# Values of the cross attention computed during the self attention, two groups at a time, and kept in device memory

### What does this kernel compute?

```python
q = (query @ Wq).reshape(nb, q_len, H, D).transpose(0, 2, 1, 3)
k = (key @ Wk).reshape(nb, q_len, KVH, D).transpose(0, 2, 1, 3)
v = (value @ Wv).reshape(nb, q_len, KVH, D).transpose(0, 2, 1, 3)
...
q = q * cos + _rotate_half(q) * sin
k = k * cos + _rotate_half(k) * sin
...
attn = jax.nn.softmax(scores, axis=-1)
x = jnp.einsum('bhqk,bhkd->bhqd', attn, v)
x = x.transpose(0, 2, 1, 3).reshape(nb, q_len, H * D)
return x @ Wo
```

### What was edited?

The values of all eight groups are computed between the blocks of the self attention, in 16 units of 24 passes: each unit makes 256 rows of the context times the value weights of two groups (256 columns). The result has tokens on partitions, so no transposes follow. ScalarE copies it to a stage, the DMA queue writes it to device memory, and each step of the cross attention loads its values from there. For this the context is loaded and split at the start; the second half of it lies in the place of x's second half, and is copied by DMA to its own place before that is written. Without values, a step has five projections in place of six; their third one goes to a third bank, both turned probabilities share one, and the order on all engines is new. The low part of the values moves from VectorE to GpSimd.

```diff
+            def context_values(u):
+                f, v = divmod(u, 4)
+                hf = v // 2
+                if v == 0:
+                    pe.wait_ge(vg_lo, f + 1)
+                if u in (0, 2):
+                    pe.wait_ge(ctx_lo, NK * (hf + 1))
+                if u:
+                    pe.wait_ge(vg_out, u)
+                w = [vg_hi[:, :, :, :], vg_low[:, f % 2, :, :, :]]
+                for t in range(2):
+                    for k in range(NK):
+                        m = passes(PJ[1][:, t * QT:(t + 1) * QT], [h[:, k, tok(v % 2 * 2 + t)] for h in ctx[hf]],
+                                   [h[:, :, k, :] for h in w], k == 0, k == NK - 1)
+                m.then_inc(vg_mm, 1)
...
+        units_early = {1: 0, 2: 2, 5: 6, 7: 9, 11: 14}
+        units_late = {1: 1, 2: 3, 3: 4, 4: 5, 5: 7, 6: 8, 7: 10, 8: 11, 9: 12, 10: 13, 11: 15}
+        pair_splits = {3: 1, 6: 2, 9: 3}
...
+        def bank2(n):
+            return (PJ[0], PJ[1], TR[1], PJ[0], PJ[1])[n]
+        def prob_bank(i, c):
+            return TR[c] if i == STEPS2 - 1 and not isinstance(i, Step) else TR[0]
...
+            for c in range(2):
+                sp.dma_start(ctx_raw[c], ctxT_in[c]).then_inc(ctx_ld[c], 16)
             sp.wait_ge(w_lo, NPROJ)
-            load_qkv(sp, 1)
-            sp.wait_ge(w_lo, 2 * NPROJ)
-            sp.dma_start(cT_raw[:, :, :], ctxT_in[0]).then_inc(ctx_ld[0], 16)
-            sp.wait_ge(ctx_lo, NK)
-            sp.dma_start(cT_raw[:, :, :], ctxT_in[1]).then_inc(ctx_ld[1], 16)
+            load_pair(sp, 0)
+            load_pair(sp, 1)
+            for u in range(4 * GP):
+                f, v = divmod(u, 4)
+                hf, t = v // 2, v % 2 * 2
+                sp.wait_ge(vg_out, u + 1)
+                for i in range(2):
+                    sp.dma_start(v_store[2 * f + i][hf][:, t:t + 2, :], stage[u % 2][:, :, i, :]).then_inc(vg_kept[u % 2], 16)
+                if v == 3 and f + 2 < GP:
+                    load_pair(sp, f + 2)
...
TensorE, a step of the cross attention:
-                for n in range(4):
-                    projection(n)
-                if not first:
-                    turn_probs2(i - 1, 0)
-                    turn_probs2(i - 1, 1)
-                projection(4)
+                projection(0)
+                projection(1)
+                if not first:
+                    turn_probs2(i - 1, 0)
+                projection(2)
+                if not first:
+                    turn_probs2(i - 1, 1)
+                projection(3)
                 if not first:
                     attend2(i - 1, 0)
                     attend2(i - 1, 1)
-                projection(5)
+                projection(4)
                 if not first:
-                    projected(0)
                     attend2(i - 1, 2)
                     attend2(i - 1, 3)
-                    projected(1)
-                    projected(2)
-                turn_values2(i)
-                if not first:
-                    projected(3)
+                    for t in range(NO):
+                        project_out2(i - 1, t)
                 scores2(i, first)
...
ScalarE, self attention:
+            def keep_context_values(u):
+                act.wait_ge(vg_mm, u + 1)
+                if u >= 2:
+                    act.wait_ge(vg_kept[u % 2], 32 * (u // 2))
+                nc.scalar.activation(stage[u % 2][:, :, :, :], PJ[1][:, :].rearrange("p (t i d) -> p t i d", t=2, i=2),
+                                     ACT.Copy).then_inc(vg_out, 1)
...
GpSimd, self attention:
-                if n == B + 1:
+                if n == 0:
                     context_lo(0)
-            context_lo(1)
+                    pair_lo(0)
+                    context_lo(1)
...
VectorE, mask_and_shift: the loops over c joined
-                for c in range(2):
                     dve.wait_ge(a2.score_free, count(SC2 * i + c + 1))
                     nc.vector.tensor_reduce(mx[:, 0, c, :], ...
-                for c in range(2):
                     dve.wait_ge(a2.s_self, count(4 * i + c + 1))
```

More of the change, by code:

```diff
@@ L47 @@
 NPROJ, NROPE, NPAIR = 2 + J, 1 + J, 3
+GP = G // 2
 VW = P - 2 * D1
-SC2, TR2 = 2, 3
+SC2 = 2
 NO, NOU = 4, 2
@@ L112, in build @@
         x = sb(common, "x", [P, NT, D])
-        xT = [sb(common, f"xT{h}", [P, NK, TOK], F32R) for h in "hl"]
+        xT_hi = sb(common, "xTh", [P, NK, TOK], F32R)
+        with ExitStack() as below:
+            ctx_raw1 = sb(below, "ctx_raw1", [P, NK, TOK])[:, :, HT:]
+        xT = [xT_hi, sb(common, "xTl", [P, NK, TOK], F32R)]
         const = sb(common, "const", [P, NCONST])
+        with ExitStack() as below:
+            vg_low = sb(below, "vg_low", [P, 2, 2, NK, P], F32R)
         wq_raw, wo_raw = (sb(common, n, [P, 4, D]) for n in ("wq_raw", "wo_raw"))
-        wk_raw, wv_raw = (sb(common, n, [P, NK, P]) for n in ("wk_raw", "wv_raw"))
+        wk_raw = sb(common, "wk_raw", [P, NK, P])
         wq = [sb(common, f"wq{h}", [P, 4, D], F32R) for h in "hl"]
@@ L126, in build @@
         xn = sb(common, "xn", [P, 2, D])
-        vT2 = xn[:, 0, :]
-        c0T = [sb(common, f"c0T{h}", [P, NK, HT], F32R) for h in "hl"]
+        c0T_hi = sb(common, "c0Th", [P, NK, HT], F32R)
+        with ExitStack() as below:
+            ctx_raw0 = sb(below, "ctx_raw0", [P, NK, HT])
+        c0T = [c0T_hi, sb(common, "c0Tl", [P, NK, HT], F32R)]
         mx = sb(common, "mx", [P, 2, 2, G])
@@ L151, in build @@
             o1 = [sb(early, f"o1{h}", [P, J, P], F32R) for h in "hl"]
+            wv_raw = sb(early, "wv_raw", [P, NK, P])
+            stage = [sb(early, f"stage{i}", [P, 2, 2, P]) for i in range(2)]
+            wv = [sb(early, f"wv{h}", [P, NK, P], F32R) for h in "hl"]
+            vg_hi = sb(early, "vg_hi", [P, 2, NK, P], F32R)
+        vT1 = wv_raw[:, :, :].rearrange("p b (e t) -> p b e t", e=2)
         s1 = [s1_0[:, :, :, :]] + [wo_raw[:, 2 * i:2 * i + 2, :].rearrange("p c (g k) -> p c g k", g=G) for i in range(2)]
         with late:
-            cos2, sin2 = sb(late, "cos2", [P, TOK]), sb(late, "sin2", [P, TOK])
-            cT = [c0T, [sb(late, f"c1T{h}", [P, NK, HT], F32R) for h in "hl"]]
+            c1T = [sb(late, f"c1T{h}", [P, NK, HT], F32R) for h in "hl"]
             cap2 = sb(late, "cap2", [P, B, T], BF16)
@@ L165, in build @@
             pT2 = [[sb(late, f"pT2{h}{i}", [P, 2, 2, P], F32R) for h in "hl"] for i in range(2)]
-        cT_raw = wq_raw
+            v_raw = [sb(late, f"v_raw{i}", [P, HB // 2, P]) for i in range(2)]
+            sb(late, "apart", [P, 480])
+            cos2, sin2 = sb(late, "cos2", [P, TOK]), sb(late, "sin2", [P, TOK])
+        ctx = [c0T, [v[:, :, HT:] for v in xT]]
+        ctx_raw = [ctx_raw0[:, :, :], ctx_raw1]
+        cT = [c0T, c1T]
+        vg_raw = [wq_raw[:, 2 * i:2 * i + 2, :].rearrange("p i (k d) -> p i k d", k=NK) for i in range(2)]
+        v_store = nc.dram_tensor("v_store", (G, 2, P, HB // 2, P), F32).ap()
         xn_last = wo_raw
@@ L209, in build @@
         rope_late = sem("rope_late")
-        ctx_hi, ctx_lo = sem("ctx_hi"), sem("ctx_lo")
+        ctx_hi, ctx_lo, ctx_kept = sem("ctx_hi"), sem("ctx_lo"), sem("ctx_kept")
+        vg_split, vg_lo, vg_mm, vg_out = (sem(n) for n in ("vg_split", "vg_lo", "vg_mm", "vg_out"))
+        vg_ld, vg_kept, v_ld = sems("vg_ld", 2), sems("vg_kept", 2), sems("v_ld", 2)
+        v_hi, v_lo = sem("v_hi"), sem("v_lo")
         pos_self, row_T, table = sem("pos_self"), sem("row_T"), sem("table")
@@ L234, in quarter, with place @@
             return slice(s * QT, (s + 1) * QT)
+        def place(n):
+            return tok(n % 4 if n < NT else n - NT)
         def half(hf):
@@ L273, in norm_bank @@
         def norm_bank(n):
-            return TR[0] if 4 <= n < 2 * NT - 2 else TR[n % 2]
+            return TR[0] if n >= 4 else TR[n % 2]
+        def prob_bank(i, c):
+            return TR[c] if i == STEPS2 - 1 and not isinstance(i, Step) else TR[0]
+        def bank2(n):
+            return (PJ[0], PJ[1], TR[1], PJ[0], PJ[1])[n]
         def one_out(bank):
@@ L330, in _ @@
             sp.dma_start(wo_raw[:, 1, :], wo_in[1][:, 1, :]).then_inc(wo_ld, 16)
[L331 to L337, removed]
+            with sp.Fori(1, G) as w:
+                sp.wait_ge(w_lo, 5 * w + 6)
+                load_kq(sp, w + 1)
+                sp.wait_ge(v_lo, 2 * w - 1)
+                load_values(sp, w, 0)
+                sp.wait_ge(wo_lo, 4 * w + 4)
+                load_wo(sp, w + 1)
+                sp.wait_ge(v_lo, 2 * w)
+                load_values(sp, w, 1)
+            sp.wait_ge(w_lo, 5 * G + 6)
             sp.dma_start(qw_i8.bitcast(I32), qw_in).then_inc(ffn_ld[0], 16)
@@ L380, in project1 @@
                         t = passes(bank1(s, u)[:, e * QT:(e + 1) * QT], [h[n][:, k, :] for h in w_pieces],
-                                   [h[:, k, quarter(s)] for h in xT], k == 0, k == NK - 1)
+                                   [h[:, k, quarter(s % 2)] for h in xT], k == 0, k == NK - 1)
```

(112 more changed lines are left out.)

128 lines of the change are left out of this document (72 added, 56 removed).

### What does the profiler show before the change?

The page is one execution under the profiler, slowest core; times in us unless marked ns, Lnnn a source line. Parts: engine busy times, 40 slices in busy tenths (PEclk is TensorE's granted clock), DMA queues, the critical chain, the costliest instruction groups (busy, mean ns, idle before and its releaser), DMA issues.

```text
span 809.7 us, 14039 instructions
## 1 busy us (share of the span) xinstructions
PE 725.3 (90%) x5024; PEld 586.5 (72%) x5024; DVE 582.4 (72%) x920; ACT 363.2 (45%) x934; POOL 536.0 (66%) x491
## 2 busy tenths in 40 slices
PE   5768998679599999999999999999999999999584
PEld 4658896567477777878777787877778778777451
DVE  5685668875486867668686766868676686868887
ACT  4587787663243434344343534433353443334332
POOL 3675767876586659558675955867595586756246
PEclk9898999989799999999999999999999999999796
DMA  8000000013042010201101020120102010000002
GB/s 319 2 1 2 1 2 14 26 66 117 6 138 71 10 53 0 78 0 52 66 12 52 0 78 0 52 68 10 52 0 78 0 52 13 0 26 1 1 24 81
DMA packets 9518, 32.80 MB, mean 41 GB/s; under 512 B 1296, under 2 KB 1424, under 8 KB 7056
## 3 DMA queue, kind: packets, MB, share of 16 engines
q1 hardware_dynamic: 9104, 31.37, 11.1%
q0 software_dynamic: 384, 1.05, 0.5%
HBM read 30.32 MB, written 2.10 MB: 40 GB/s over the span
## 4 chain that ended last, share of the span: by engine, by line
PE 55%; DVE 20%; POOL 11%; issue 8%; ACT 4%; DMA 2%; SPq 0%; POOLq 0%; DVEq 0%; ACTq 0%
PE bank L356 14%; PE bank L358 13%; PE bank L357 13%; PE bank L549 6%; POOL rot_sb L1093 3%; DVE o2l_sb L1324 2%; PE both L578 2%; DVE xn_sb L1216 2%; POOL xn_sb L965 2%; POOL q2l_sb L965 2%; DVE rot_sb L1314 1%; PE bank L471 1%; POOL rest_sb L965 1%; PE both L356 1%; PE both L358 1%
## 5 line engine op out<-in xcount | busy, mean ns | idle before, releaser
L356 PE MATMUL bank<-xTh_sb,wqh_sb 128*128 128x512 f32 (+1 forms) x320 | 123.0, 384 | 0.9 <-DVE xn_sb L1307 0.6
L357 PE MATMUL bank<-xTl_sb,wqh_sb 128*128 128x512 f32 (+1 forms) x320 | 119.6, 374 | 0.0
L358 PE MATMUL bank<-xTh_sb,wql_sb 128*128 128x512 f32 (+1 forms) x320 | 119.5, 374 | 0.0
L356 PE MATMUL bank<-woh_sb,o2h_sb 128*128 128x512 f32 x256 | 106.5, 416 | 13.7 <-DVE o2l_sb L1324 13.7
L357 PE MATMUL bank<-wol_sb,o2h_sb 128*128 128x512 f32 x256 | 101.9, 398 | 0.0
L358 PE MATMUL bank<-woh_sb,o2l_sb 128*128 128x512 f32 x256 | 101.8, 398 | 0.0
L1302 DVE TENSOR_TENSOR rot_sb<-bank,cos_sb 128x512 f32<-128x512 f32 x80 | 55.3, 692 | 54.5 <-PE bank L358 23.0
L1330 DVE TENSOR_TENSOR x_sb<-x_sb,bank 128x512 f32<-128x512 f32 x64 | 43.9, 687 | 57.4 <-PE bank L358 56.9
L1116 POOL TENSOR_TENSOR s_sb<-s_sb,rs_sb 128x512 f32<-128x512 f32 x30 | 30.7, 1044 | 73.7 <-DVE rs_sb L1433 73.7
L356 PEld LDWEIGHTS bank<-woh_sb,o2h_sb 128*128 128x128 f32 x256 | 48.6, 190 | 32.3 <-issue 16.6
L356 PEld LDWEIGHTS bank<-xTh_sb,wqh_sb 128*128 128x128 f32 x320 | 60.6, 189 | 14.7 <-issue 1.0
(11 more groups left out here) (221 smaller groups left out, 2358.8 us busy)
## 6 DMA issues: line engine op xcount, KB each, us to landing
wq_raw_sb<-wq SPq DMA_DIRECT2D x9, 1024.0 KB, 7.0
wo_raw_sb<-wo SPq DMA_DIRECT2D x8, 1024.0 KB, 4.7
wv_raw_sb<-wv SPq DMA_DIRECT2D x9, 256.0 KB, 2.7
wk_raw_sb<-wk SPq DMA_DIRECT2D x9, 256.0 KB, 3.0
x_sb<-x SPq DMA_DIRECT2D x8, 256.0 KB, 7.8
wq_raw_sb<-ctxT SPq DMA_DIRECT2D x2, 1024.0 KB, 5.0
out<-x_sb SPq DMA_DIRECT2D x8, 256.0 KB, 2.0
s_sb<-mask SPq DMA_DIRECT2D x4, 128.0 KB, 4.5
```

What stands on the lines that cost most here:

```text
L356: nc.tensor.matmul(o, lhs[0], rhs[0], start=first, stop=False)
L357: nc.tensor.matmul(o, lhs[0], rhs[1], start=False, stop=False)
L358: return nc.tensor.matmul(o, lhs[1], rhs[0], start=False, stop=last)
```

### How fast was the old version?

| | |
|---|---|
| median of 3 runs | 811.45 us (811.28 to 811.62) |
| the profiled execution | 811.49 us, span 809.7 us |
| TensorE (PE) busy | 725.3 us, 90% of the span |
| VectorE (DVE) busy | 582.4 us, 72% |
| ScalarE (ACT) busy | 363.2 us, 45% |
| GpSimd (POOL) busy | 536.0 us, 66% |
| read from, written to device memory | 30.32 MB, 2.10 MB |
| chain that ended last | PE 55%, DVE 20%, POOL 11%, ACT 4%, issue 8% |

### Did it help?

Change in run time: +0.22%.

The kernel after takes 812.8 us (median of 20 runs, 809.92 to 814.14), the kernel before 811.07 us (20 runs, 808.9 to 812.37). The ratio is 1.0022, with a 95% interval of 1.0012 to 1.0033. So 19 us were forecast to go, and about 2 us came. The two profiled executions took 813.53 and 811.49 us (spans 811.7 and 809.7).

What follows compares the result with a forecast made beforehand. TensorE was taken to bound the cross attention. From 811.5 us: 53 less for the steps, 6 more for waiting, 34 more in the self attention, 6 less around its end, giving 792 us, between 777 and 807 us.

Steps and rivals of the forecast that it cites:

- TensorE bounds the steps: Cross attention: TensorE sets the time, so the 3.3 us taken off it per step shorten the end nearly one for one.
- 0.35 us of new waiting in a step: Cross attention: the new order was to cost 0.3 to 0.5 us of new waiting per step, 6 us in all.
- 12 of 46 us hidden: Self attention: of 46 us of returning TensorE passes, 12 us were to fit into idle time, leaving 34 us longer.
- The start of the self attention: Context and value splits on GpSimd move to this start; the forecast's sum held no cost for it.
- The way to slower: Self attention hides nothing, splits delay GpSimd 10 us (+56), steps give back only 34 us: about 833 us; slower, chance 0.09.
- 6 us saved around the end of the self attention: Around 180 us, where TensorE stands for 11 us of 60, splits leaving the stretch were to save 6 us.

### Why was the prediction wrong?

What was argued: the cross attention is bound by TensorE, each of its 16 steps loses 3.3 us of TensorE (twelve passes and four transposes), and gets about 0.35 us of new waiting; the same passes return in the self attention as 46 us, of which 12 us are hidden in its pauses, and 6 us are saved around its end. That made 792 us (the terms add up to 792.5). Measured were 812.8 us against 811.07 us.

**The main cause.** The change moves work of TensorE out of a stage that TensorE limits into one that, with this work in it, TensorE limits too: its busy time only went from 725.3 to 721.3 us. The self attention, to the end of step 0, became 34.5 us longer, and the 15 steps after it 33.5 us shorter. Runs show the larger part of both halves. The values are computed in 16 units of 24 passes, put between the blocks of the self attention. With 352 of these 384 passes left out, 42 us of TensorE, the time was 784.5 us (one run), so these passes cost 28.3 us, 26.0 us of them by the end of step 0. And the steps gave back less than they could: with GpSimd's low parts of the next weights moved behind its low parts of the queries, and nothing left out, the time was 797.0 us, 0.982 of the kernel before. So 15.8 us were lost to an order of operations on GpSimd, which was nowhere in the prediction's sum.

**TensorE bounds the steps: right.** Steps without splits of the next weights fell from 35.5 to 31.2 us, by more than the 3.3 us of work; the new order also ended a wait of 0.8 us (12.5 us in 15 steps, for the low part of the attended values), which makes up the rest.

**0.35 us of new waiting in a step: this step failed first.** I argued from shares: VectorE and GpSimd kept a quarter of the step free, so they should not add to the path. But GpSimd's work in a step is not spread out. From the first sum of the rotation to the last low part of the queries it is one line of operations, handed to ScalarE and back, and it begins only after the softmax. In every second step it also held the next weights' low parts, three of them ahead of the last query's, 3.9 us. Before, the step had 35.3 us and room for it. Of 31.2 us it has none, and the scores waited 2.3 us. These steps lasted 34.2 us, some 35.4 or 35.6. In one of the longest, the scores ran at a granted clock of 0.63 after that wait and took 4.4 us, not 2.8 (kernel after; us, PE, PEld, DVE, ACT, POOL, PE clock, DMA):

```profile
486.00:490.00 4.00, 2.22 (x10) 1.46 (x8) 0.83 (x2) 1.90 (x4) 3.26 (x4) 1.00 0.27 66
490.60:495.00 4.40, 4.40 (x97) 4.40 (x98) 2.12 (x4) 0.43 (x1) 2.29 (x2) 0.63 0.18 43
```

With the next weights' low parts put behind the queries', all these steps lasted 31.7 us.

I looked for the new wait at the turned probabilities, where two projections come ahead in place of four. It is there too, but costs 2 us over all steps but step 1.

**12 of 46 us hidden: right in size.** From block 2 to block 12, 14 units (39.9 us) made the stretch 29.1 us longer, so 10.8 us were hidden; of the 42 us of passes left out in the run above, about 14 us had been hidden. But the 12 us were a guess from 29 us of idle time between 20 and 180 us, and not all of that lay where units stand; that it came out so close is in part luck.

**The start of the self attention: put at nothing in the sum of the forecast.** The way to slower named the splits at the start, but by another path: that they hold back GpSimd's key blocks and products. What waited were the units' own first passes. TensorE stood for 8.6 us until their low parts were there: ScalarE rounds the high parts only behind the exponentials of block 0, and GpSimd then needs 7.4 us for the low parts. After that the first unit ran at a granted clock of 0.50, the level of 1.2 GHz. From block 0 to block 2 the kernel took 13.1 us more, 5.7 us of which are the passes of two units at full clock; with nearly all passes left out, 9.0 us remained there. When the same low parts were taken by VectorE and came 3.9 us later, though GpSimd's keys came 6 us earlier, block 2 began 3.4 us later and the kernel took 816.7 us: this wait is on the path. How much of it a better order could win as a whole was not tried beyond 2 us.

**6 us saved around the end of the self attention: little of it.** From block 15 to the end of step 0 there are 4.0 us less, which holds the 3.3 us of values that step 0 no longer projects: 0.7 us saved, not 6. TensorE stands in this stretch for 18.0 us, before it stood for 18.3. The splits did leave it, but the copy of the context's second half came in, and the longest stand, at the scores of step 0, only went from 9.1 to 8.6 us. The chain of waits of the kernel after, with the row of GpSimd that issues the copy's first part:

```profile
213.90 0.71 POOL wql_sb L1060
...
215.14 0.85 POOL L1186 DMA_DIRECT2D c1Th_sb<-xTh_sb  x1
...
215.99 7.01 DMA c1Tl_sb<-xTl_sb
...
223.09 0.61 ACT xTh_sb L760
```

The norm of x's second half can't be written before that copy has landed, 7.0 us, and TensorE stands for 4.2 us until the norm is there. That this costs the missing time is read from the chain, not shown by a run. The kernel holds the copy only for the last unit (over near 169 us) and the scores of block 15 (over at 202 us), but its place in GpSimd's order lets it begin only at 215.1 us; an earlier place was not tried.

**Step 1** was to be 2.9 us shorter and is 3.1 us longer. Its turned probabilities come after two projections, but GpSimd first has the low parts of the output weights, whose load lands late; TensorE waits 3.9 us. Before, four projections covered this. It waits another 1.2 us at the scores, and its granted clock is 0.91 over the step, where it was 1.00 before. This too was only read.

The sum of the misses: to the end of step 0 I had 25 us (34 - 6 - 2.9) and got 34.5, a miss of 9.4 us, near the wait at the start. For steps 1 to 15 I had 44.2 us less and got 33.5, a miss of 10.7 us. The rest was 1.1 us longer. Together 21 us, the distance from 792 to 813.

### What carries over to other kernels?

Work moved from a stage bound by an engine into another stage bound by the same engine wins only the idle time that it fills there. Count that idle time only where the moved work will really stand in the engine's order, and add what its first piece must wait for. When the bounding engine of a step gets shorter, don't compare shares of busy time; take the longest line of dependent operations through the other engines, from the event that starts it to the one that the bounding engine needs, and see what else stands in that line. Work for later, as the next weights' low parts here, belongs behind it: the move left no work out and was worth 15.8 us.

### What did the runs show of the hardware?

An operation taken off a busy engine need not shorten the line in which it stood. The low part of the values (1.3 us) went from GpSimd to VectorE, and no step became shorter (812.68 us, was 812.8): 0.74 us of it had filled a pause in which GpSimd waited for ScalarE, and GpSimd's next subtraction, which now met the moved one on VectorE, took 1.62 us, not 1.16.

VectorE and GpSimd slowed each other when both subtracted or multiplied from SBUF. In the kernel in which VectorE takes the low parts at the start, ahead of its own norm part, four of them take 2.49 us while GpSimd is idle, and 4.71 us while GpSimd makes its keys; the two key operations take 1.49 us each, and 1.04 us later on, while VectorE is idle:

```profile
39.29 2.49 DVE L1507 TENSOR_TENSOR c0Tl_sb<-ctx_raw_sb,c0Th_sb 128x512 fp32r<-128x512 f32 x4
41.70 1.22 DVE L1510 TENSOR_TENSOR vg_low_sb<-wq_raw_sb,vg_hi_sb 128x1024 fp32r<-128x1024 f32 x1
42.83 4.71 DVE L1507 TENSOR_TENSOR xTl_sb<-ctx_raw_sb,xTh_sb 128x512 fp32r<-128x512 f32 x4
```

```profile
43.46 1.49 POOL L1106 TENSOR_TENSOR kdh_sb<-k1h_sb,const_sb 128x512 fp32r<-128x512 f32 x1
44.91 1.49 POOL L1106 TENSOR_TENSOR kdl_sb<-k1l_sb,const_sb 128x512 fp32r<-128x512 f32 x1
...
57.50 1.04 POOL L1106 TENSOR_TENSOR kdh_sb<-k1h_sb,const_sb 128x512 fp32r<-128x512 f32 x1
```

The Trainium skill, page "SBUF — State Buffer", section "Summary: rules for kernel authors", says that a VectorE operation with two SBUF inputs and a GpSimd operation that reads SBUF block each other, the second until the first is done. The rows agree: both engines' operations are longer when they meet, and 2.49 us and twice 1.04 us, one after the other, would make 4.6 us, near the 4.71 us that they took together. So work moved from one of the two to the other can gain less than its own duration.
